# A gated cross-attention layer on one core: tile 0's first pass rewritten, and residual, statistics, maxima trip and weight rounding moved within the steps

## The chip, the cores and the metric

The kernel runs on one core of a Trainium2 chip. The time is device microseconds of one execution; lower is better. Engines are named as in the profile: PE (TensorE), PEld (its weight loads), DVE (VectorE), ACT (ScalarE), POOL (GpSimd) and SP (SyncE, which here only issues transfers). "SPq" and "ACTq" in a row mean the time in which that engine's queue issues a transfer.

## The reference

Sixteen samples of 64 channels by 256 positions go through a layer with a gated cross-attention and a gated feed-forward part. All inputs and outputs are float32.

```python
x = x + tanh(g_xattn[0]) * xattn(layernorm(x), ctx_2048, Wq, bq, Wk, bk, Wv, bv, Wo, bo)
x = x + tanh(g_ffn[0]) * ffn(layernorm(x), w_gating, w_linear)

# xattn: q = Wq x, k = Wk c, v = Wv c over the 64 channels; 8 heads of 8 channels,
# rotary on the first 4 channels of each head of q and k (positions 0..255),
# scores / sqrt(8), softmax over 256 positions, weighted sum of v, Wo
# ffn: operands rounded to e4m3 before each dot, bf16 out of each dot:
#   gelu(x w_gating[0]) * (x w_gating[1]), then w_linear; 256 -> 1024 -> 256
```

The layernorm is over the 256 positions.

## The kernel before, in words

**Tiles.** A tile is two samples: 64 channels of one sample on partitions 0 to 63, of the other on 64 to 127, 256 positions in the free dimension. There are 8 tiles (`TILES`), 8 heads (`H`). Nothing is scheduled by a planner: each engine's program is written out by hand, in one loop over steps k that `run_steps` drives, and semaphores tie them together. Every engine runs its own part of step k in program order.

**The pipeline.** Step k works on several tiles at once: it projects tile k+4 (`project`), splits tile k+3 (`split`), brings in tile k+2 (`bring`), computes raw scores and their maxima for tile k+1 (`maxima`), the shifted scores, their exponentials and the weighted sums for tile k (`exps`), the division, the output projection and the residual of tile k-1 (`finish`), and the second layernorm and its transposition for tile k-2 (`turned`). Steps -4 to -1 fill the pipeline; steps 0 to 7 carry exponentials.

**Project and split.** PE projects a tile into PSUM: `project_direct` (two parts, into `misc`) and `project_rotated`. ACT takes these out with the bias (`take_direct`: `rope_a` and the passed half of `qk`; `take_rotated`: `rope_b`). POOL multiplies by cosine and sine and adds (`rotate_by_cos`, `rotate_by_sin`), which completes `qk`. Float32 q and k are then split into three bfloat16 terms: ACT rounds `qk` to `parts[:, 0]` (`take_part0`), POOL subtracts (`split_first`, `left1`), ACT rounds the rest (`take_part1`), POOL subtracts again (`split_second`). Each term that is ready is written by SP to a DRAM buffer in the layout that the products need (`send_first`, `send_second`, `send_third`: eight writes in all), and `bring_in` reads the tile back in four transfers to `q_exp` and `k_exp`. There is one `parts` buffer: `take_part0` of a tile waits until all eight writes of the tile before have landed.

**Maxima and exponentials.** For each head j PE computes raw scores into one of three PSUM rings of two banks (`ring`), DVE reduces them to negated maxima (`reduce_max`). After four heads PE transposes the maxima, ACT rounds them (`take_max`), DVE computes the rest (`lower`), and SP carries both to two rows of `q_exp` (`max_trip`, one for each half of the heads). PE then computes the transposed scores with these rows included (`scores`), ACT takes the exponential, and PE does the weighted sums (`weigh`).

**Finish and second norm.** DVE divides in four pieces, PE projects (`out_projection`), ACT applies the gate (`take_y`), POOL adds the residual (`residual`), DVE takes statistics (`second_stats`, `second_moments`), POOL turns them into scale and shift (`second_norm`), ACT normalizes and rounds (`apply_second`), PE transposes (`turn_rows`) and ACT copies (`take_turned`).

**Feed-forward weights.** Three blocks of 1 MB are loaded on ACT's queue, DVE computes powers of two from them (`weight_powers`, in the fill), and POOL rounds each in two halves of two operations each (`add_weights`, `round_weights`), one half in each of steps 0 to 5. After the last step the feed-forward part runs over all tiles.

The values v are projected by PE (`project_v`) and copied by ACT (`take_v`) in steps -4 to -2; `v_bank` names their PSUM banks.

## Time and profile before

| | |
|---|---|
| median of three runs | 210.9 us (210.87, 210.90, 212.41) |
| the profiled execution's own time | 212.08 us |
| its span in the trace | 210.3 us |
| mean granted clock of TensorE | 0.855 |
| PE, DVE, ACT, POOL busy | 147.5, 145.4, 119.7, 89.2 us |
| first and last exponential start | 51.2 and 168.4 us |

The span runs from the first to the last recorded event. The profiled execution lies 1.8 us above its span and 1.2 us above the median of the timed runs. The page cuts the span into 40 slices of 5.26 us; each digit is a busy share in tenths.

### The profile page before, as it was taken

How to read it: one execution, taken by the hardware profiler on the slowest of the kernel's cores; microseconds unless marked ns; L12 is line 12 of the kernel's file. 1: busy time of each engine (PE TensorE's matmuls, PEld its weight loads, DVE VectorE, ACT ScalarE, POOL GpSimd, SP SyncE). 2: the span in 40 equal slices, each digit the busy share in tenths (PEclk: the TensorE clock that was granted, in tenths of full speed). 3: DMA queues.
4: the chain of work that ended last, by engine and by line, in shares of the span. 5: the costliest groups of instructions: out<-in, count | busy, mean ns of one | idle time of the engine just before them, and what ended most of it. 6: DMA issues, size and time to landing. Idle time of an engine off the chain costs nothing.

```text
span 210.3 us, 3790 instructions
## 1 busy us (share of the span) xinstructions
PE 147.5 (70%) x1361; PEld 70.4 (33%) x1364; DVE 145.4 (69%) x209; ACT 119.7 (57%) x201; POOL 89.2 (42%) x104
## 2 busy tenths in 40 slices
PE   0372288265987888895795796799797868569940
PEld 0150247012433333442352243234343323226630
DVE  6404698947577965974984985968995057956982
ACT  0253054033595973974974585457678896366911
POOL 7247348071366496397398267803012121300001
PEclk9998558855599997999999589559999999979985
DMA  4699977494492392491382292700000000000025
GB/s 98 192 344 291 290 172 139 76 194 106 94 169 46 73 184 49 96 189 21 82 189 39 55 202 48 142 13 0 2 5 3 0 3 0 2 0 0 3 50 150
DMA packets 22010, 20.03 MB, mean 95 GB/s; under 512 B 3132, under 2 KB 19644, under 8 KB 21992
## 3 DMA queue, kind: packets, MB, share of 16 engines
q1 hardware_dynamic: 19496, 15.85, 36.1%
q10 hardware_dynamic: 2448, 3.80, 6.3%
q8 instruction: 11, 0.18, 0.4%
q0 software_dynamic: 48, 0.13, 0.3%
q14 instruction: 7, 0.06, 0.1%
HBM read 12.31 MB, written 7.34 MB: 93 GB/s over the span
## 4 chain that ended last, share of the span: by engine, by line
PE 27%; issue 21%; SPq 12%; POOL 10%; DVE 9%; DMA 9%; ACT 9%; ACTq 1%; POOLq 1%
PE pv_ps L899 11%; PE ring L883 5%; DMA parts_dram<-parts 5%; DVE max_cols L714 5%; ACT probs L611 4%; SPq L328 4%; PE misc L833 3%; SPq L335 3%; PE ring L870 3%; PE misc L920 2%; POOL w_up L413 2%; SPq L359 2%; POOL w_sum L408 2%; DMA q_exp<-max_low 2%; DMA x_sb<-in_x 2%
## 5 line engine op out<-in xcount | busy, mean ns | idle before, releaser
L714 DVE TENSOR_REDUCE max_cols<-ring 128x4 f32<-128x1024 f32 x64 | 76.4, 1208 | 14.1 <-PE ring L870 13.8
L611 ACT ACTIVATE probs<-ring 128x1024 f32<-128x1024 f32 x64 | 64.7, 1020 | 28.0 <-PE ring L883 27.9
L899 PE MATMUL pv_ps<-probs,v_ext 128*32 128x256 f32 x512 | 38.4, 422 | 6.2 <-DVE o_t L731 3.4
L883 PE MATMUL ring<-q_exp,k_exp 50*128 50x256 bf16 x256 | 27.2, 297 | 10.0 <-DVE max_cols L714 5.6
L870 PE MATMUL ring<-k_exp,q_exp 48*128 48x256 bf16 x256 | 27.8, 304 | 6.5 <-ACT probs L611 2.9
L899 PEld LDWEIGHTS pv_ps<-probs,v_ext 128*32 128x32 f32 x512 | 14.7, 117 | 21.1 <-issue 9.6
L833 PE MATMUL misc<-xn_sb,w_proj 128*64 128x256 f32 x42 | 15.9, 506 | 7.9 <-DVE xn_sb L684 7.3
L422 POOL TENSOR_TENSOR left<-qk,parts 128x512 f32<-128x512 f32 x8 | 9.8, 1220 | 26.3 <-ACT parts L558 23.7
L458 POOL TENSOR_TENSOR x_sb<-x_sb,attn_y 128x256 f32<-128x256 f32 x8 | 5.8, 729 | 31.1 <-ACT attn_y L571 31.1
L883 PEld LDWEIGHTS ring<-q_exp,k_exp 50*128 50x128 bf16 x256 | 8.0, 97 | 32.2 <-DVE max_cols L714 13.6
L870 PEld LDWEIGHTS ring<-k_exp,q_exp 48*128 48x128 bf16 x256 | 12.2, 104 | 14.6 <-ACT probs L611 6.0
L427 POOL TENSOR_TENSOR parts<-left,parts 128x512 bf16<-128x512 f32 x8 | 9.4, 1177 | 16.1 <-ACT parts L562 16.1
L833 PE MATMUL misc<-ctx_sb,w_proj 128*64 128x256 f32 x42 | 16.0, 507 | 0.0
L749 DVE BATCH_NORM_STATS2 stats<-x_sb 128x6 f32<-128x256 f32 x8 | 3.4, 424 | 17.4 <-POOL x_sb L458 17.4
L408 POOL TENSOR_TENSOR w_sum<-w_stage,w_pow 128x1024 f32<-128x1024 f32 x6 | 14.1, 2348 | 0.0
L630 ACT ACTIVATE ctx_sb<-ring 128x512 bf16<-128x512 f32 x16 | 9.8, 611 | 5.8 <-PE ring L995 5.7
L852 PE MATMUL ring<-w_proj,ctx_sb 128*128 128x128 f32 x32 | 7.4, 414 | 6.7 <-DMA ctx_sb<-in_ctx 6.7
L995 PE MATMUL ring<-xn_t,w_gate 128*128 128x512 bf16 x29 | 9.4, 397 | 2.6 <-ACT xn_t L591 1.8
L909 PE MATMUL misc<-ident_f,max_cols 128*16 128x128 f32 x32 | 7.1, 307 | 5.5 <-ACT qk L533 4.3
L833 PEld LDWEIGHTS misc<-xn_sb,w_proj 128*64 128x64 f32 x42 | 6.0, 174 | 14.1 <-issue 13.6
L920 PE MATMUL misc<-o_norm,w_out 128*128 128x256 f32 x32 | 9.5, 422 | 1.6 <-DVE o_norm L744 1.6
L286 POOL DMA_DIRECT2D out<-x_sb x1 | 0.8, 828 | 22.6 <-DVE x_sb L804 22.6
(87 smaller groups left out, 242.4 us busy)
## 6 DMA issues: line engine op xcount, KB each, us to landing
q_exp<-parts_dram SPq DMA_DIRECT2D x16, 192.0 KB, 3.9
k_exp<-parts_dram SPq DMA_DIRECT2D x16, 192.0 KB, 4.5
w_stage<-in_w_gating ACTq DMA_DIRECT2D x2, 1024.0 KB, 8.7
parts_dram<-parts SPq DMA_DIRECT2D x32, 64.0 KB, 3.2
parts_dram<-parts SPq DMA_DIRECT2D x16, 96.0 KB, 2.3
parts_dram<-parts SPq DMA_DIRECT2D x8, 192.0 KB, 3.3
w_stage<-in_w_linear ACTq DMA_DIRECT2D x1, 1024.0 KB, 16.9
parts_dram<-parts SPq DMA_DIRECT2D x8, 128.0 KB, 2.7
```

Of the source, the lines that this page charges most:

```text
L408: nc.gpsimd.tensor_tensor(w_sum[:], half_of(w_stage[n], c), half_of(w_pow[n], c), ALU.add).then_inc(wts_sum, 1)
L422: nc.gpsimd.tensor_tensor(left1[:], qk[i % 2][:], parts[:, 0, :], ALU.subtract).then_inc(left_ready, 1)
L427: nc.gpsimd.tensor_tensor(parts[:, 2, :], left1[:], parts[:, 1, :], ALU.subtract).then_inc(part2_ready, 1)
L611: nc.scalar.activation(probs[:, j % 4].rearrange("p s r -> p (s r)"), ring_of("exp", k, j)[:], ACT.Exp, scale=SCORE_SCALE).then_inc(exp_do ...
L630: nc.scalar.activation(gelu_b[:, slot, at], ffn_ps[chunk][0], ACT.Gelu_apprx_tanh).then_inc(gelu_ready, 1)
L714: nc.vector.tensor_reduce(max_cols[:, half, :, 2 * h:2 * h + 2], ring_of("max", i, j)[:].rearrange("p (s c t) -> p s c t", s=S, c=KC), AX. ...
L833: mm = nc.tensor.matmul(dst[SIDE * n:SIDE * n + SIDE, :], w_proj[:, (2 * part + n) * SIDE:(2 * part + n + 1) * SIDE], src[:, cols(i, T)], ...
L870: mm = nc.tensor.matmul(dst[:, (s * KC + c) * T:(s * KC + c + 1) * T], q_exp[i % 3][side, j * T + c * P:j * T + (c + 1) * P], k_exp[i % 3] ...
L883: mm = nc.tensor.matmul(dst[:, (s * KC + c) * T:(s * KC + c + 1) * T], k_exp[i % 3][side, at + c * P:at + (c + 1) * P], q_exp[i % 3][side, ...
L899: mm = nc.tensor.matmul(pv_ps[32 * g:32 * g + 32, m * T:(m + 1) * T], v_ext[:, (i * KC + c) * S * H + s * H + 4 * m + 2 * j + hl, :], prob ...
L920: mm = nc.tensor.matmul(misc[:, 0:T], w_out[:, m, :], o_norm[:, m, :], start=(m == 0), stop=(m == 1))
L995: mm = nc.tensor.matmul(dst, w[:, c * HID + f * P:c * HID + (f + 1) * P], xn_t[:, half, c, :], start=(c == 0), stop=(c == KC - 1))
```

## The change

**The fill.** The steps -4 to -2 are gone; each engine has instead a piece of straight code ahead of step -1. Tile 0's rotation and both subtractions go from POOL to DVE, which reads PSUM directly with a fused operation (`by_cos`, `by_sin`), and the passed half of tile 0 goes to a bank of its own (`passed_bank`), so that PE projects both parts of tile 0 without a wait between them. ACT issues three of tile 0's eight part writes itself. There are now two `parts` buffers with a semaphore each. An activation on a constant loads ACT's table ahead of the gates. The rest of x and ctx is issued without the wait for the biases; the identity, the output weights and their bias are loaded on ACT's queue; of the three weight blocks the first is loaded early and the other two after tile 0 is back from DRAM. The values of tiles 0 to 5 are projected in the straight code, those of tiles 6 and 7 and the bias in step -1, into `pv_ps`.

**The steps.** POOL adds the residual ahead of `round_weights` (steps 2 and 3) and after both weight operations in steps 4 to 7, where no rotation is left; weight halves are done in steps 2 to 7. The powers of weight blocks 1 and 2 are computed on DVE in steps 3 and 5. `second_stats` and `second_norm` of tile k-1 no longer stand at the end of step k but near the beginning of step k+1, and `apply_second` moves from j == 2 to j == 4. On SP the first-half `max_trip` of tile k+1 stands ahead of `send_second` and `send_third`, five writes.

```diff
@@ memory and banks
-        parts = sb("parts", [P, 3, 2 * T], BF16)
+        parts = [sb(f"parts{p}", [P, 3, 2 * T], BF16) for p in range(2)]
-            for k in range(-4, TILES):
+            for k in range(-1, TILES):
+        def passed_bank(i):
+            return ring[0][:, 0:T] if i == 0 else misc[:, T:2 * T]
@@ SP
+            send_first(0)
+            send_third(0)
+            load_ones()
+            bring_in(0)
+            send_first(1)
+            send_second(1)
+            send_third(1)
             def step(k, project, split, bring, maxima, exps, finish, turned):
                 if exps:
                     max_trip(k, 1)
-                if bring and k < 0:
+                if bring:
                     bring_in(k + 2)
                 if split:
                     send_first(k + 3)
-                if bring and k >= 0:
-                    bring_in(k + 2)
+                if maxima:
+                    max_trip(k + 1, 0)
                 if split:
                     send_second(k + 3)
                     send_third(k + 3)
-                if maxima:
-                    max_trip(k + 1, 0)
@@ POOL
+            first_rstd(0, 0, 1)
+            first_rstd(1, 1, 2)
+            pool.wait_ge(b_loaded, 16 * B_DMAS)
+            rotate_by_cos(1)
+            rotate_by_sin(1)
+            split_first(1)
+            first_rstd(2, EARLY, TILES)
+            split_second(1)
+            rotate_by_cos(2)
+            rotate_by_sin(2)
                 if split:
                     split_first(k + 3)
+                if turned:
+                    second_norm(k - 2)
...
-                if k in range(6):
-                    add_weights(k // 2, k % 2)
+                if k >= 2:
+                    add_weights((k - 2) // 2, k % 2)
+                if k >= 4:
+                    round_weights((k - 2) // 2, k % 2)
                 if project:
                     rotate_by_sin(k + 4)
-                if k in range(6):
-                    round_weights(k // 2, k % 2)
                 if finish:
                     residual(k - 1)
-                    second_norm(k - 1)
+                if k in (2, 3):
+                    round_weights(0, k % 2)
@@ ACT
+            take_direct(0)
+            take_part0(0)
+            take_part1(0)
+            act.wait_ge(part1_ready, 1)
+            store_repeated(act, 0, 0, 3, 2, 1)
+            store_terms(act, 0, 1, 3, 2, 0)
+            take_direct(1)
+            take_rotated(1)
+            take_v(0)
+            take_part0(1)
+            take_v(1)
+            take_part1(1)
+            take_direct(2)
+            take_rotated(2)
+            for i in range(2, V_EARLY):
+                take_v(i)
+            act.wait_ge(expanded[0], EXPANDED)
+            load_weights(1)
+            load_weights(2)
@@ ACT, take_part0
-                wait(act, parts_stored, PARTS_STORED * i)
-                wait(act, part2_ready, i)
+                wait(act, parts_stored[i % 2], PARTS_STORED * (i // 2))
@@ DVE
+            dve.wait_ge(direct_done, 1)
+            nc.vector.scalar_tensor_tensor(by_cos[:], misc[:, 0:T], b_proj[:, 0:1], rope_sb[:, 0, :], ALU.add,
+                                           ALU.mult).then_inc(direct_taken, 1)
...
+            nc.vector.tensor_tensor(left1[:], qk[0][:], parts[0][:, 0, :], ALU.subtract).then_inc(left_ready, 1)
...
-            for n in range(3):
-                weight_powers(n)
+            weight_powers(0)
...
-                    if j == 7 and finish:
-                        second_stats(k - 1)
-                        second_moments(k - 1)
+                    if j == 6 and k in (3, 5):
+                        weight_powers(1 + (3, 5).index(k))
+                    if j == 1 and turned:
+                        second_stats(k - 2)
+                        second_moments(k - 2)
@@ PE
+            project_direct(0)
+            project_rotated(0)
+            pe.wait_ge(direct_taken, 2)
+            project_direct(1)
+            pe.wait_ge(rotated_taken, 1)
+            project_rotated(1)
+            project_v(0)
+            project_v(1)
+            pe.wait_ge(direct_taken, 4)
+            project_direct(2)
+            pe.wait_ge(rotated_taken, 2)
+            project_rotated(2)
+            for i in range(2, V_EARLY):
+                project_v(i)
```

On POOL, step 3 of the kernel before runs as follows (`x_sb` is the residual's operand, `spread` to `shift` belong to the second norm, `w_sum` and `w_up` to the weights):

```order
L422 TENSOR_TENSOR left<-qk,parts 128x512
L433 TENSOR_TENSOR by_cos<-rope_a,rope_sb 128x256
L427 TENSOR_TENSOR parts<-left,parts 128x512
L408 TENSOR_TENSOR w_sum<-w_stage,w_pow 128x1024
L438 TENSOR_TENSOR by_sin<-rope_b,rope_sb 128x256
L443 TENSOR_TENSOR qk<-by_cos,by_sin 128x256
L413 TENSOR_TENSOR w_up<-w_sum,w_pow 128x1024
L458 TENSOR_TENSOR x_sb<-x_sb,attn_y 128x256
L448 TENSOR_SCALAR spread<-moments 128x1
L449 TENSOR_SCALAR minus_mean<-moments 128x1
L452 TENSOR_TENSOR rstd<-spread,minus_half 128x1
L454 TENSOR_TENSOR shift<-minus_mean,rstd 128x1
```

The same step of the changed kernel:

```order
L430 TENSOR_TENSOR left<-qk,parts 128x512
L456 TENSOR_SCALAR spread<-moments 128x1
L457 TENSOR_SCALAR minus_mean<-moments 128x1
L460 TENSOR_TENSOR rstd<-spread,minus_half 128x1
L462 TENSOR_TENSOR shift<-minus_mean,rstd 128x1
L441 TENSOR_TENSOR by_cos<-rope_a,rope_sb 128x256
L435 TENSOR_TENSOR parts<-left,parts 128x512
L416 TENSOR_TENSOR w_sum<-w_stage,w_pow 128x1024
L446 TENSOR_TENSOR by_sin<-rope_b,rope_sb 128x256
L451 TENSOR_TENSOR qk<-by_cos,by_sin 128x256
L466 TENSOR_TENSOR x_sb<-x_sb,attn_y 128x256
L421 TENSOR_TENSOR w_gate<-w_sum,w_pow 128x1024
```

The residual now precedes the rounding, and the four small operations of the second norm stand near the head of the step, for the tile before.

On ACT, the fill of the kernel before from the first rounding of tile 0 to that of tile 2:

```order
L558 CAST parts<-qk 128x512
L529 ACTIVATE rope_a<-misc,b_proj 128x256
L533 ACTIVATE qk<-misc,b_proj 128x256
L562 CAST parts<-left 128x512
L539 ACTIVATE rope_b<-pv_ps,b_proj 128x256
L551 COPY v_ext<-ring 128x16x8 x4
L558 CAST parts<-qk 128x512
```

And of the changed kernel from tile 0's first rounding to the two late weight blocks:

```order
L581 CAST parts<-qk 128x512
L585 CAST parts<-left 128x512
L308 DMA parts_dram<-parts 64x2x256 x2
L301 DMA parts_dram<-parts 64x4x256
L553 ACTIVATE rope_a<-misc,b_proj 128x256
L557 ACTIVATE qk<-misc,b_proj 128x256
L563 ACTIVATE rope_b<-pv_ps,b_proj 128x256
L575 COPY v_ext<-ring 128x16x8 x2
L581 CAST parts<-qk 128x512
L575 COPY v_ext<-ring 128x16x8 x2
L585 CAST parts<-left 128x512
```

Both roundings of tile 0 now stand ahead of everything of tile 1, and three part writes stand between them and tile 1.

On SP, the end of a step of the kernel before (writes of the second and third terms, then the trip of the first-half maxima):

```order
L335 DMA parts_dram<-parts 64x2x256 x2
L328 DMA parts_dram<-parts 64x4x256
L328 DMA parts_dram<-parts 64x2x256
L328 DMA parts_dram<-parts 64x6x256
L321 DMA q_exp<-max_high 2x8x128
L321 DMA q_exp<-max_low 2x8x128
```

In the changed kernel:

```order
L338 DMA q_exp<-max_high 2x8x128
L338 DMA q_exp<-max_low 2x8x128
L308 DMA parts_dram<-parts 64x2x256 x2
L301 DMA parts_dram<-parts 64x4x256
L301 DMA parts_dram<-parts 64x2x256
L301 DMA parts_dram<-parts 64x6x256
```

The two rows of the trip have passed the five writes.

## Rows read from the trace of the kernel before

**Rows 1.** Timeline, fill up to 25 us: start, duration, engine, line, what

```profile
8.68 0.63 PE L833 MATMUL misc<-ctx_sb,w_proj 128*64 128x256 f32 x1
...
11.11 0.47 ACT L533 ACTIVATE qk<-misc,b_proj 128x256 f32<-128x256 f32 x1
...
15.10 0.63 ACT L558 CAST parts<-qk 128x512 bf16<-128x512 f32 x1
...
15.88 1.15 POOL L422 TENSOR_TENSOR left<-qk,parts 128x512 f32<-128x512 f32 x1 [0.94 <-ACT parts L558]
...
17.92 1.23 SPq L335 DMA_DIRECT2D parts_dram<-parts  x2
...
18.84 2.06 DVE L673 BATCH_NORM_STATS2 stats<-x_sb 128x6 f32<-128x256 f32 x6 [9.37 <-DMA x_sb<-in_x]
...
22.98 2.03 DVE L684 TENSOR_SCALAR xn_sb<-x_sb,moments,rstd 128x256 f32<-128x256 f32 x6 [1.46 <-POOL rstd L399]
```

**Rows 2.** Chain that ended last: writes of tiles 0 and 1 until landed

```profile
20.90 6.65 DMA parts_dram<-parts
...
36.71 4.34 DMA parts_dram<-parts
```

**Rows 3.** Timeline, fill from 25 us to the first exponential

```profile
30.73 3.26 PE L852 MATMUL ring<-w_proj,ctx_sb 128*128 128x128 f32 x16
...
33.85 1.70 POOL L438 TENSOR_TENSOR by_sin<-rope_b,rope_sb 128x256 f32<-128x256 f32 x1
...
35.45 0.83 PE L870 MATMUL ring<-k_exp,q_exp 48*128 48x256 bf16 x12 [0.50 <-ACT out_bias L519]
...
41.54 0.62 ACT L558 CAST parts<-qk 128x512 bf16<-128x512 f32 x1 [5.91 <-DMA parts_dram<-parts]
...
42.35 0.42 SPq L359 DMA_DIRECT2D k_exp<-parts_dram  x1
...
47.74 0.61 PE L870 MATMUL ring<-k_exp,q_exp 48*128 48x256 bf16 x4 [0.95 <-DMA k_exp<-parts_dram]
...
51.23 1.94 ACT L611 ACTIVATE probs<-ring 128x1024 f32<-128x1024 f32 x2 [1.44 <-PE ring L883]
```

**Rows 4.** Steps 0 to 7, each from first exponential: length, engines, clock, transfers

```profile
51.23:66.23 15.00, 12.60 (x132) 5.25 (x128) 10.16 (x10) 10.24 (x15) 8.42 (x7) 0.80 0.58 108
66.23:80.96 14.73, 12.22 (x152) 5.65 (x148) 10.41 (x12) 10.94 (x17) 10.18 (x9) 1.00 0.57 110
80.96:96.23 15.27, 14.01 (x154) 6.17 (x150) 12.14 (x16) 11.74 (x19) 10.04 (x12) 0.89 0.54 105
96.23:112.55 16.32, 12.38 (x154) 5.86 (x150) 12.14 (x16) 11.64 (x18) 11.08 (x13) 1.00 0.46 100
112.55:128.71 16.16, 13.02 (x142) 5.61 (x138) 12.35 (x16) 10.54 (x15) 9.24 (x11) 0.79 0.51 99
128.71:146.29 17.58, 14.64 (x138) 6.27 (x134) 14.26 (x19) 9.69 (x14) 7.74 (x11) 0.71 0.25 47
146.29:158.98 12.69, 10.60 (x134) 4.84 (x134) 11.30 (x16) 9.39 (x14) 1.93 (x6) 1.00 0.01 3
158.98:169.41 10.43, 8.36 (x101) 3.73 (x102) 3.10 (x7) 9.22 (x12) 1.95 (x6) 1.00 0.01 2
```

The columns are: stretch, its length, busy time and count of PE, PEld, DVE, ACT and POOL, the granted clock of PE, the DMA engines' share and GB/s.

**Rows 5.** Timeline, the boundary of steps 3 and 4: POOL, then DVE

```profile
110.44 2.35 POOL L413 TENSOR_TENSOR w_up<-w_sum,w_pow 128x1024 bf16<-128x1024 f32 x1
112.75 0.73 POOL L458 TENSOR_TENSOR x_sb<-x_sb,attn_y 128x256 f32<-128x256 f32 x1
...
113.51 0.43 DVE L749 BATCH_NORM_STATS2 stats<-x_sb 128x6 f32<-128x256 f32 x1 [3.18 <-POOL x_sb L458]
```

**Rows 6.** The waits, one line: total us, times, longest

```profile
DVE stats L749 <- POOL x_sb L458: 17.4, 5, 5.5
```

**Rows 7.** Timeline, PE behind the first-half trip of tile 1

```profile
65.80 0.39 PE L883 MATMUL ring<-q_exp,k_exp 50*128 50x256 bf16 x4 [1.15 <-DMA q_exp<-max_low]
```

**Rows 8.** Timeline, one of a weight block's two powers on DVE

```profile
26.76 1.23 DVE L693 TENSOR_SCALAR w_pow<-w_pow 128x2048 f32<-128x2048 f32 x1
```

More of the change, by code:

```diff
@@ L215, in flamingo_layer @@
         part2_ready = sem("part2_ready")
-        parts_stored = sem("parts_stored")
+        parts_stored = [sem(f"parts_stored{p}") for p in range(2)]
+        table_loaded = sem("table_loaded")
         expanded = [sem(f"expanded{p}") for p in range(2)]
@@ L287, in store, with store_terms, store_repeated @@
                           .rearrange("c (i t) -> c i t", t=T)).then_inc(stored, 16)
+        def store_terms(eng, i, of_k, first, count, part):
+            dst = parts_dram[i % 2, of_k][first:first + count].rearrange("a e d s h t -> (d s h) (a e) t")
+            src = parts[i % 2][SIDE * of_k:SIDE * of_k + SIDE, part:part + count, :]
+            eng.dma_start(dst, src.rearrange("p a (e t) -> p (a e) t", e=2)).then_inc(parts_stored[i % 2], 16)
+        def store_repeated(eng, i, of_k, first, count, part):
+            for e in range(2):
+                dst = parts_dram[i % 2, of_k][first:first + count, e].rearrange("a d s h t -> (d s h) a t")
+                src = parts[i % 2][SIDE * of_k:SIDE * of_k + SIDE, part:part + 1, e * T:(e + 1) * T]
+                eng.dma_start(dst, src.broadcast_to((SIDE, count, T))).then_inc(parts_stored[i % 2], 16)
         block = stack.enter_context(nc.Block())
@@ L614, in step @@
                         take_part0(k + 3)
-                    if j == 2 and turned:
+                    if j == 4 and turned:
                         apply_second(k - 2)
```

134 lines of the change are left out of this document (71 added, 63 removed).

## The prediction

> **What bounds the kernel now.** I read the page first: PE and DVE are busy for about 70% of the span, ACT for 57%, POOL for 42%, so no engine is the bound throughout, and what counts is which wait ends last in each stage. The first and the last exponential cut the span into three: 51.2 us of fill, 118.2 us of steps, and 41 us of feed-forward. The change touches the first two.
>
> *The fill* [rows 1 to 3]. Tile 0's products with the raw scores start at 35.45, the first exponential at 51.23. Two delays stand out. Before 35.45, tile 0 goes through ACT and POOL mixed with other work, its writes take 6.65 us from the last issue to landing [rows 2], since 3 MB of weights and the rest of x and ctx are on their way, and x itself is there only at 18.84. After 35.45, ACT waits 5.91 us for the writes of tile 1 before it may overwrite the one parts buffer [rows 3]; behind that rounding, in ACT's order, stand the takeouts of tile 3 and the maxima of tile 0.
>
> *The steps* [rows 4 to 7]. The reader should compare step 6, without projection, split or weights, 12.69 us, with steps 3 to 5, which take 16.3, 16.2 and 17.6 us though no engine but PE and, in step 5, DVE is busy for over 13 us. POOL rounds a weight half for 2.35 us, then adds the residual, and only then can DVE take statistics; DVE waits 3.18 us there [rows 5] and 17.4 us in five such waits [rows 6], with the next tile's maxima queued behind it. The granted clock is 1.00 in steps 1, 3, 6 and 7, but 0.89, 0.79 and 0.71 in steps 2, 4 and 5, where PE had waited for those maxima: it falls between its two levels, 2.4 and 1.2 GHz, and the following products run at half speed. So a stall costs its own time and some after it.
>
> **The fill, part by part.** Tile 0's direct parts end at 9.3 as before [rows 1]; the rotated part, half as much and now without a wait, ends at 10.4. DVE does the sine product, then the addition. Its 256-wide operations are not in the trace in this form; the normalizing ones are 0.34 each (six in 2.03), POOL's 0.73; I take 0.45, so `qk` is done at 11.4. ACT rounds in 0.63 (12.1), DVE subtracts 512 columns: between twice 0.34 and POOL's 1.15, I take 0.7, as DVE works on the same data as in those rows (12.9); ACT rounds again (13.6), DVE subtracts (14.4). Before, these two were at 17.9 and 19.2. ACT now issues three writes at 0.62 each (from the pair in 1.23), until 15.5. Only then does it serve tile 1: rope_a, passed half and rope_b at 0.47 less their overlap, 16.8; POOL's sine product and addition with a gap, 18.5; ACT's rounding 19.2; POOL's subtraction 20.4. Behind it POOL computes the scale for tiles 2 to 7, in about 1.4 us (DVE waited 1.46 for it), and DVE normalizes tile 2 by 22.3. x should be no cover or bar here: it is issued 1.3 us sooner and against one weight block in place of three, so it lands well before 18.84. PE projects tile 2 in 2.0 + 1.1 us (25.5) and then four tiles' values; 3.26 us before, with part of it at full clock [rows 3]; I take 3.8 after this much idle time. Tile 0's maxima start at 29.3 in place of 35.45.
>
> Is tile 0 back by then? Its last write is issued at 15.7; with 4.3 to 6.65 us to land [rows 2], reads issued in 1.7 us and 5.0 us until usable (last issue ends 42.8, PE goes on at 47.74, [rows 3]), it is back at 27 to 29. It is hidden, just.
>
> From the first product to the first exponential it took 15.8 us before. Eight reductions of 1.2 us are 9.8, the trip and the start 1.7; the rest, 4.3, is the parts wait, which two buffers remove. What comes in is PE's values of tiles 6 and 7 and their copies on ACT between the maxima, 0.8 us each. So 13.1 us, and the first exponential at 42.4. Tile 1 is needed at 39.4: SP issues its eight writes behind tile 0's reads, 20.8 to 25.8, landing 4.34, reads 1.7, 5.0: 36.8. The two late weight blocks are issued at about 30 and compete with these reads; that eats the 2.6 us of slack before it costs. **Fill: 8.8 us less**, between 5 (landings of 6.65 us for tiles 0 and 1 and slow reads) and 11 (ACT and PE catch up at full clock).
>
> The earlier table load, identity and output weights cost ACT some 2 us of issue at a time when it waits for PE anyway; if tile 0 were ready sooner they would be on the path.
>
> **The steps, part by part.** The statistics of a tile are needed only for its transposition at j == 7 of the step after; moved to j == 1 of that step they wait for nothing, since the residual was added up to 3 us before. The residual itself goes out of the way of 2.35 us in steps 2 and 3; in steps 4 to 7 it is behind 4.7 us of weights, but nobody waits for it until the next step. What is late next is the balance of the engines. Step 1 has full clock and lost only at its end about 1.3 us to the first of the five waits, so 13.4; step 0 lost 1.15 us to the first-half trip [rows 7], which now passes five writes, 3.1 us of issue. With POOL, ACT and DVE each at 11 to 12.5 us of work in steps 2 and 3, I do not go below step 1's figure. My lengths: step 0 14.0, step 1 13.8, step 2 14.0, step 3 14.8, step 4 12.9, step 5 14.6, step 6 12.7, step 7 10.4; together 107.2 against 118.2. Steps 4 and 5 stand on step 6's 12.69; steps 3 and 5 get two powers of 1.23 us each on DVE [rows 8], of which I count 1 and 2 us on the path. **Steps: 11 us less**, between 5 and 13.
>
> What SP moves: the five writes of tile k+3 leave 1.1 us or more later, waiting for the trip's maxima. They are read back only in the next step.
>
> One rule speaks against the moved powers. POOL's sine product took 1.70 us beside a power on DVE in the fill and 0.73 us elsewhere. The Trainium skill says why (GPSIMD Engine Reference, the table at its head): POOL shares its SBUF interfaces with VectorE, and contends with VectorE instructions in a 2-port mode or with two SBUF inputs. By it the four powers moved into steps 3 and 5 would stretch POOL's work by up to 1 us each; the time would then be 2 to 4 us more if POOL were on the path there, and nothing if not.
>
> I count nothing for that, as POOL's residual has room until the next step.
>
> The feed-forward part keeps its 41 us: its order is the same, and the last weight half is rounded in step 7, where POOL has 2 us of work in 10.4.
>
> **The sum.** Against the profiled execution: 212.1 - 8.8 - 11.0 = 192.3 us. It lay 1.2 us above the median, so the forecast is 191.1 us.
>
> **Rivals.** (a) *The fill turns into a wait for transfers.* If tile 1 is held up by the late weight blocks and by landings of 6.65 us, its reads end at 42 to 44 and the first exponential comes at 46 to 47: 4 to 5 us gained in place of 8.8, 195 to 196 us. For it: transfers were at full share from 10 to 26 us. Against: 2 MB less is queued at that time.
>
> (b) *The steps stay at 15 us,* because PE, ACT and DVE interlock anyway: six steps at 15 plus 23.1 is 113.1, 5 us gained, 197 us. For it: steps 0 and 1 took 15.0 and 14.7 with at most one of these waits. Against: the half clock in 4 and 5 goes too.
>
> (c) *SP's chain becomes the bound, and the kernel slower.* A step's first-half trip, five writes (3.1 us), their landing, four reads (1.7), three writes of the next tile (1.9) and the trip again (1.1) form a ring now, since the writes stand behind the trip. Its period is 7.8 us plus the landing. At 3.3 to 6.65 us of landing that is 11 to 14.5, under or at the step. It decides from 6.2 us on; at 10.7 us of landing, the steps 0 to 4 would take 18.5 us each, 23 us more than I forecast, 214 us. No landing in the steps is near that, as the DMA share is 0.5.
>
> (d) *Better*: fill 11, steps 13, 187 us.
>
> That the change does not do what it says can be excluded for the parts buffer and the order on POOL, which the program shows.
>
> **How the numbers follow.** Forecast (187.5 to 195) 0.70; (a) 0.12; (b) 0.11; (d) 0.05; (c) 0.02. The range 186 to 198.5 takes in the forecast, (a), (b) and (d) but their ends. About 1% (2 us) is what a measurement of this kernel can tell from no change. All cases but (c) lie over 2 us below 210.9; with a little for a mixture of (a), (b) and unseen stalls that brings it back: faster 0.96, within 1% 0.02, slower 0.02.
>
> **What would show it.** In the trace after: first exponential near 42.4, tile 0's first raw scores near 29.3; no DVE wait for the residual at the steps' ends; granted clock near 1.00 from step 1 on; steps of 13 to 15 us, the eight together near 107. It would be wrong if PE waits for q_exp or k_exp from DRAM in the fill or in steps 0 to 4, or if the clock stays at half after the fill.

## The result: faster, and less than forecast

The changed kernel takes 199.26 us (median of four, 198.44 to 199.91) against 210.88 us: a ratio of 0.945, 95% interval 0.940 to 0.949. The forecast was 191.1 us with a range of 186 to 198.5, so the direction was right and the size was not; the time lies just outside the range. The profiled execution took 199.91 us with a span of 198.1 us, so 1.8 us lie around the span as before, and the spans can be compared: 12.2 us less. Executions of one kernel differ together with their granted clock (the late loads below took 191.7 to 200.6 us at mean clocks of 0.94 to 0.87), so the ratios leave out executions over 1.5% above the fastest of their kernel, while the medians take in all.

Where the 12.2 us come from is read from four marks.

| from the traces, us | before | forecast | after |
|---|---|---|---|
| tile 0's first raw scores | 35.45 | 29.3 | 31.01 |
| first exponential | 51.23 | 42.4 | 45.23 |
| the eight steps together | 118.2 | 107.2 | 111.5 |
| behind the steps, to the end of the span | 40.9 | 41 | 41.3 |

The fill gave 6.0 us in place of 8.8, the steps 6.7 in place of 11.0, and the feed-forward part lost 0.4.

The timeline of the fill after the change, where the columns are as in [rows 1]:

```profile
9.81 0.43 DVE L716 BATCH_NORM_STATS2 stats<-x_sb 128x6 f32<-128x256 f32 x1 [2.62 <-DMA x_sb<-in_x]
...
12.03 0.48 DVE L750 SCALAR_TENSOR_TENSOR by_sin<-pv_ps,b_proj,rope_sb 128x256 f32<-128x256 f32 x1
...
13.79 0.69 DVE L757 TENSOR_TENSOR left<-qk,parts 128x512 f32<-128x512 f32 x1 [0.75 <-ACT parts L581]
...
31.01 0.39 PE L941 MATMUL ring<-k_exp,q_exp 48*128 48x256 bf16 x4
...
32.71 0.57 SPq L363 DMA_DIRECT2D k_exp<-parts_dram  x1
...
41.90 0.61 PE L941 MATMUL ring<-k_exp,q_exp 48*128 48x256 bf16 x4 [2.94 <-DMA k_exp<-parts_dram]
...
44.59 0.61 PE L954 MATMUL ring<-q_exp,k_exp 50*128 50x256 bf16 x4 [1.55 <-issue]
...
45.23 1.94 ACT L658 ACTIVATE probs<-ring 128x1024 f32<-128x1024 f32 x2 [1.90 <-PE ring L954]
```

The costs taken for DVE hold: 0.48 for the fused operation (0.45 forecast), 0.69 for 512 columns (0.7). But tile 1's x, for which DVE waits in its program order ahead of tile 0's rotation, comes 2.2 us later than before, at 9.81; and tile 1's reads, issued by 33.28, are usable only at 41.90, 8.6 us later, where [rows 3] had 5.0. PE waits 2.94 us for them, in front of the transposition of tile 0's second-half maxima, and stands for another 1.55 us ahead of the first shifted scores, for which the profile names no releaser. The parts wait of [rows 3], 5.91 us on ACT, is gone.

These marks differ between runs with the same fill. In the twelve runs below that load the first weight block and x as here, tile 1's x is taken at 7.53 to 9.21 and tile 0's first raw scores start at 28.9 to 30.0, round the forecast 29.3; in this profile both are the latest. The first exponential comes at 43.4 to 45.9 wherever the two late weight blocks are loaded as here.

The eight steps after, each from its first exponential, columns as in [rows 4]:

```profile
45.23:59.07 13.84, 12.36 (x128) 5.07 (x124) 9.60 (x9) 10.16 (x15) 4.50 (x5) 0.80 0.47 106
59.07:72.24 13.17, 12.15 (x148) 5.63 (x148) 11.74 (x15) 10.73 (x18) 5.16 (x6) 1.00 0.59 132
72.24:85.75 13.51, 12.42 (x150) 5.78 (x150) 12.12 (x17) 11.54 (x19) 9.18 (x12) 1.00 0.56 123
85.75:101.23 15.48, 12.46 (x154) 5.97 (x154) 15.08 (x19) 11.76 (x19) 12.92 (x13) 1.00 0.43 104
101.23:115.44 14.21, 13.03 (x138) 5.49 (x134) 12.29 (x17) 10.34 (x15) 9.48 (x9) 0.76 0.48 106
115.44:130.94 15.50, 10.93 (x142) 5.24 (x142) 15.36 (x19) 9.63 (x14) 8.68 (x9) 1.00 0.31 61
130.94:144.74 13.80, 11.81 (x134) 5.08 (x130) 11.77 (x16) 9.59 (x13) 6.68 (x7) 0.88 0.01 3
144.74:156.75 12.01, 10.11 (x102) 4.34 (x102) 3.61 (x9) 9.23 (x12) 7.47 (x10) 0.86 0.01 2
```

Steps 0 to 2 are as forecast or better (40.5 us for 41.8). Steps 3 to 7 take 71.0 us where 65.4 were forecast. In steps 3 and 5, which carry the moved powers, DVE is busy for 15.1 and 15.4 us, 3 us more than in step 2; in steps 4, 6 and 7 the clock is granted at full only in part. The boundary of steps 3 and 4 shows both, in the timeline:

```profile
96.09 1.45 DVE L733 TENSOR_SCALAR w_pow<-w_stage 128x2048 int32<-128x2048 int32 x1
...
96.41 1.72 POOL L446 TENSOR_TENSOR by_sin<-rope_b,rope_sb 128x256 f32<-128x256 f32 x1
...
97.58 1.63 DVE L736 TENSOR_SCALAR w_pow<-w_pow 128x2048 f32<-128x2048 f32 x1
...
99.13 2.34 DVE L776 TENSOR_REDUCE max_cols<-ring 128x4 f32<-128x1024 f32 x2
...
100.49 0.38 PE L980 MATMUL misc<-ident_f,max_cols 128*16 128x128 f32 x2 [2.11 <-DVE max_cols L776]
...
108.14 1.02 ACT L658 ACTIVATE probs<-ring 128x1024 f32<-128x1024 f32 x1 [2.48 <-PE ring L954]
```

Two powers hold DVE for 3.1 us. Behind them come the eighth reduction of tile 4 and the first of tile 5 (the pair at 99.13). PE, whose next transposition needs the eighth, has nothing for 2.1 us, and its clock is at half of 2.4 GHz from 102 to 109 us. The reader should see that the waits of [rows 6] have gone from the steps' ends and that another stall of the same kind stands in two of those places.

### The profile page after: what moved, and what is told of

It reads as the page before. It is cut to its first block, busy times and chain, and to the rows that moved or that the text cites. A ratio compares the mean times of both kernels' runs of the same rounds, so it can differ in the third digit from the quotient of the medians.

```text
span 198.1 us, 3782 instructions
## 1 busy us (share of the span) xinstructions
PE 143.1 (72%) x1364; PEld 69.3 (35%) x1364; DVE 148.4 (75%) x214; ACT 118.5 (60%) x200; POOL 86.6 (44%) x99
## 4 chain that ended last, share of the span: by engine, by line
PE 33%; issue 19%; DVE 19%; DMA 12%; ACT 8%; SPq 5%; POOL 1%; ACTq 1%; POOLq 0%; DVEq 0%
PE pv_ps L970 15%; DVE max_cols L776 10%; ACT probs L658 6%; PE ring L954 6%; PE ring L941 5%; DMA k_exp<-parts_dram 5%; DMA parts_dram<-parts 4%; PE misc L991 4%; DMA x_sb<-in_x 3%; DVE o_t L793 2%; PE misc L900 2%; SPq L317 2%; SPq L363 1%; DVE w_pow L733 1%; SPq L308 1%
## 5 line engine op out<-in xcount | busy, mean ns | idle before, releaser
L776 DVE TENSOR_REDUCE max_cols<-ring 128x4 f32<-128x1024 f32 x64 | 76.6, 1207 | 14.0 <-PE ring L941 13.7
L970 PE MATMUL pv_ps<-probs,v_ext 128*32 128x256 f32 x512 | 37.4, 413 | 6.3 <-DVE o_t L793 4.3
L941 PE MATMUL ring<-k_exp,q_exp 48*128 48x256 bf16 x256 | 26.7, 291 | 7.4 <-ACT probs L658 4.3
L900 PE MATMUL misc<-xn_sb,w_proj 128*64 128x256 f32 x40 | 14.5, 483 | 18.1 <-DVE xn_sb L727 15.4
L970 PEld LDWEIGHTS pv_ps<-probs,v_ext 128*32 128x32 f32 x512 | 14.6, 115 | 20.7 <-issue 10.4
L430 POOL TENSOR_TENSOR left<-qk,parts 128x512 f32<-128x512 f32 x7 | 8.1, 1158 | 24.7 <-ACT parts L581 16.1
L941 PEld LDWEIGHTS ring<-k_exp,q_exp 48*128 48x128 bf16 x256 | 11.2, 99 | 15.0 <-ACT probs L658 8.8
L900 PE MATMUL misc<-ctx_sb,w_proj 128*64 128x256 f32 x40 | 14.6, 485 | 0.0
L416 POOL TENSOR_TENSOR w_sum<-w_stage,w_pow 128x1024 f32<-128x1024 f32 x6 | 14.2, 2359 | 0.0
L466 POOL TENSOR_TENSOR x_sb<-x_sb,attn_y 128x256 f32<-128x256 f32 x8 | 6.9, 857 | 13.7 <-ACT attn_y L594 13.7
L435 POOL TENSOR_TENSOR parts<-left,parts 128x512 bf16<-128x512 f32 x7 | 8.1, 1162 | 9.6 <-ACT parts L585 9.6
L1081 PE MATMUL ring<-xn_t,w_gate 128*128 128x512 bf16 x32 | 10.4, 411 | 2.3 <-ACT xn_t L614 1.8
L1081 PE MATMUL ring<-xn_t,w_up 128*128 128x512 bf16 x32 | 10.4, 410 | 0.0
L850 DVE TENSOR_TENSOR w_stage<-ctx_sb 128x1024 bf16<-128x1024 bf16 x8 | 5.5, 684 | 5.5 <-ACT ctx_sb L675 5.5
## 6 DMA issues: line engine op xcount, KB each, us to landing
w_stage<-in_w_linear ACTq DMA_DIRECT2D x1, 1024.0 KB, 13.1
```

The source lines that it names most:

```text
L416: nc.gpsimd.tensor_tensor(w_sum[:], half_of(w_stage[n], c), half_of(w_pow[n], c), ALU.add).then_inc(wts_sum, 1)
L430: nc.gpsimd.tensor_tensor(left1[:], qk[i % 2][:], parts[i % 2][:, 0, :], ALU.subtract).then_inc(left_ready, 1)
L435: nc.gpsimd.tensor_tensor(parts[i % 2][:, 2, :], left1[:], parts[i % 2][:, 1, :], ALU.subtract).then_inc(part2_ready, 1)
L776: nc.vector.tensor_reduce(max_cols[:, half, :, 2 * h:2 * h + 2], ring_of("max", i, j)[:].rearrange("p (s c t) -> p s c t", s=S, c=KC), AX. ...
L900: mm = nc.tensor.matmul(dst[SIDE * n:SIDE * n + SIDE, :], w_proj[:, (2 * part + n) * SIDE:(2 * part + n + 1) * SIDE], src[:, cols(i, T)], ...
L941: mm = nc.tensor.matmul(dst[:, (s * KC + c) * T:(s * KC + c + 1) * T], q_exp[i % 3][side, j * T + c * P:j * T + (c + 1) * P], k_exp[i % 3] ...
```

## Experiments

The kernel before ran on the same chip with each group. The changed kernel was not among them, so small differences from it are better read by the ratios than by the medians. Lengths of steps come from each run's profiled execution.

| run | median, us | ratio to before, 95% interval | first exponential | eight steps |
|---|---|---|---|---|
| changed kernel | 199.26 | 0.945 (0.940 to 0.949) | 45.2 | 111.5 |
| steps alone | 201.15 | 0.943 (0.934 to 0.951) | 52.0 | 106.1 |
| fill alone | 210.63 | 0.992 (0.987 to 0.996) | 45.9 | 121.0 |
| no powers of blocks 1, 2 | 190.19 | 0.896 (0.890 to 0.902) | 44.1 | 104.9 |
| late loads | 195.18 | 0.907 (0.899 to 0.916) | 41.0 | 115.9 |
| powers in halves | 201.27 | 0.955 (0.947 to 0.962) | 44.7 | 112.7 |
| first block behind x | 199.67 | 0.936 (0.924 to 0.948) | 44.1 | 109.2 |
| trip behind the writes | 200.59 | 0.949 (0.939 to 0.958) | 45.9 | 110.0 |
| late loads, powers in steps 0, 7 | 194.55 | 0.925 (0.917 to 0.933) | 40.5 | 107.2 |
| halves in POOL's gaps | 194.49 | 0.923 (0.918 to 0.928) | 44.0 | 107.2 |
| late loads and gaps | 191.46 | 0.911 (0.906 to 0.916) | 40.8 | 109.9 |
| late loads, no powers | 188.51 | 0.896 (0.889 to 0.902) | 40.8 | 103.4 |
| statistics back | 198.50 | 0.941 (0.935 to 0.948) | 43.4 | 110.8 |
| residual back | 199.88 | 0.943 (0.930 to 0.956) | 44.8 | 111.4 |
| both back | 204.16 | 0.966 (0.959 to 0.973) | 43.8 | 117.0 |

**The two halves of the change.** The steps' new order on the old fill, with all powers where they were. The diff is cut; the residual goes ahead of `round_weights`, the statistics of tile k-2 to j == 1 and, from step 0 on, `max_trip` ahead of `send_second` and `send_third`, as in the changed kernel, while `bring_in` stays behind `send_first`:

```diff
 # kernel before, in the steps only
+                if turned:
+                    second_norm(k - 2)
-                if k in range(6):
-                    add_weights(k // 2, k % 2)
...
+                if k >= 2:
+                    add_weights((k - 2) // 2, k % 2)
...
```

> The fill of the kernel before, with the changed order in the steps only (residual ahead of rounding, statistics a step later, trip ahead of the five writes, POOL's weight halves in steps 2 to 7); the three power blocks stay in the fill. My theory, that the late statistics were what cost in the steps and that the moved powers give some of it back: first exponential at 51, steps together near 108 against 118.2, time about 201 us. Rival, that PE, ACT and DVE interlock at 14 us and more per step whatever the order: steps no less than 111.5 as in the changed kernel, time 204 us or more.

Measured: 201.15 us, the steps together 106.1 us: 13.2 to 13.7 us for steps 2 to 6 at full clock. PE, ACT and DVE can go through a step in that time, so their interlock is not what holds it at 15 us. And the new fill with the old steps (the diff is cut, it shows only the powers):

```diff
 # changed kernel, steps as before; the powers in steps 1 and 3
-                    if j == 6 and k in (3, 5):
-                        weight_powers(1 + (3, 5).index(k))
+                    if j == 6 and k in (1, 3):
+                        weight_powers(1 + (1, 3).index(k))
```

> The new fill with the old order in the steps; the powers of blocks 1 and 2 stand in steps 1 and 3, where the old weight schedule needs them. If the two halves of the change add, the first exponential stays at 45.2 and the steps take 118 plus 2 to 5 for the powers: 206 to 209 us. Rival, that what the fill saves is given back later whatever the steps do: as before, 211 us.

Measured: 210.63 us. The first exponential comes 5.3 us sooner, the steps take 121.0 us, 2.8 more than before, and what lies behind them 42.1 in place of 40.9; so the gain of the fill is there, and three quarters of it are given back. By the median it is 1.2 us, within 1% of no change. The steps' half alone gives as much as the whole change (0.943 to 0.945). What upsets the balance is seen in the next run: the new fill puts two power blocks off into the steps.

**The powers.**

```diff
-                    if j == 6 and k in (3, 5):
-                        weight_powers(1 + (3, 5).index(k))
...
-                nc.gpsimd.tensor_tensor(w_sum[:], half_of(w_stage[n], c), half_of(w_pow[n], c),
+                nc.gpsimd.tensor_tensor(w_sum[:], half_of(w_stage[n], c), half_of(w_pow[0], c),
...
-                                        half_of(w_pow[n], c), ALU.subtract).then_inc(wts_ready, 1)
+                                        half_of(w_pow[0], c), ALU.subtract).then_inc(wts_ready, 1)
```

> The changed kernel without the powers of weight blocks 1 and 2: POOL uses block 0's powers for all three, so this part of the rounding is not computed. Theory, the powers in one piece near the end of steps 3 and 5 hold up the maxima by 2.5 to 3.1 us each and the products after them run at half clock: steps 3 to 6 fall from 15.5, 14.2, 15.5, 13.8 to about 13.5, 12.9, 12.7, 12.7, time 192 to 195 us. Rival, that they lie in slack and the steps are bound by the interlock of the engines: under 2 us, 197.5 us or more.

Measured: 190.19 us, 9 us under the changed kernel; by the ratios it is 10. Steps 3 to 7 take 13.5, 12.9, 14.0, 13.1 and 10.4 us, 63.9 together against 71.0; the first exponential is 1.1 us sooner, which is within what it varies by. Four operations that take 5.9 us together cost 7 us in the steps. In the old fill the same four took 7.1 us, since POOL's work stretched three of them, but DVE still waited 0.90 us for PE behind them:

```profile
31.14 2.17 DVE L690 TENSOR_SCALAR w_pow<-w_stage 128x2048 int32<-128x2048 int32 x1
...
35.88 5.75 DVE L714 TENSOR_REDUCE max_cols<-ring 128x4 f32<-128x1024 f32 x5 [0.90 <-PE ring L870]
```

So the old fill had room for them; no run here keeps them in the new one. The windows of steps 3, 4 and 6 of this run:

```profile
85.13:98.65 13.52, 12.42 (x150) 5.78 (x150) 12.13 (x17) 11.54 (x20) 10.95 (x13) 1.00 0.55 119
98.65:111.50 12.85, 10.84 (x138) 4.96 (x138) 12.03 (x17) 10.32 (x16) 9.70 (x9) 1.00 0.53 117
...
125.47:138.59 13.12, 10.65 (x134) 4.82 (x134) 11.66 (x16) 9.42 (x14) 6.68 (x7) 1.00 0.01 3
```

Is it their length in one piece?

```diff
-                    if j == 6 and k in (3, 5):
-                        weight_powers(1 + (3, 5).index(k))
+                    if k in (3, 4, 5, 6) and j in (2, 6):
+                        power_half(1 + (k - 3) // 2, (k - 3) % 2, j // 4)
```

> The changed kernel with each power block cut into two column halves of two operations, one operation at j == 2 and one at j == 6 of steps 3 to 6; same work, no operation over about 0.7 us. Theory, it is the 3 us in one piece at the steps' end that lets PE run dry and then lose its clock: most of the 7 us that leaving the powers out gave come back, steps 3 to 7 near 66 in place of 71, 194 us. Rival, that the DVE work itself is the price, wherever it stands: steps 3 to 7 at 69 or more, 197.5 us or more.

Measured: 201.27 us; the theory, that the 3 us in one piece are the price, falls. The timeline of DVE in step 5 of this run shows why, and that of POOL beside it:

```profile
116.74 2.37 DVE L743 TENSOR_SCALAR w_pow<-w_stage 128x1024 int32<-128x1024 int32 x1
119.03 1.21 DVE L787 TENSOR_REDUCE max_cols<-ring 128x4 f32<-128x1024 f32 x1
120.16 1.42 DVE L812 TENSOR_TENSOR o_t<-o_t,inv_sum 128x256 f32<-128x256 f32 x1
...
116.20 2.36 POOL L416 TENSOR_TENSOR w_sum<-w_stage,w_pow 128x1024 f32<-128x1024 f32 x1
118.63 2.67 POOL L421 TENSOR_TENSOR w_up<-w_sum,w_pow 128x1024 bf16<-128x1024 f32 x1
...
125.81 0.67 DVE L747 TENSOR_SCALAR w_pow<-w_pow 128x1024 f32<-128x1024 f32 x1
```

A half power that began 0.5 us into POOL's weight addition took 2.37 us, 0.5 us past that addition's end; the next, with POOL idle for most of it, took 0.67. These are the two different operations of a power; the first kind also took 0.67 with POOL idle, in the run with the powers in steps 0 and 7. The division behind it, 0.41 elsewhere, took 1.42 beside POOL's rounding; in the changed kernel it took 1.02 beside POOL's weight addition. So what stretches is DVE's operation, by its place relative to POOL. The same pieces in other places:

```diff
+                    if k in (3, 4) and j in (2, 3):
+                        power_half(1, k - 3, j - 2)
+                    if k in (5, 6) and j in (4, 5):
+                        power_half(2, k - 5, j - 4)
```

> The four half powers of the run with halves, same work, in other places: block 1's at j == 2 and 3 of steps 3 and 4, block 2's at j == 4 and 5 of steps 5 and 6, where POOL was idle in the trace. Theory now: a power on DVE waits for the operation that POOL has under way, 2.37 us beside a 2.36 us weight addition against 0.67 alone, so the place relative to POOL is the price: no power over 0.9 us, steps 3 to 7 near 66, 195 us. Rival, that the places within DVE's own order matter and not POOL: no better than the run with halves, 200 us.

Measured: 194.49 us. No half power is over 0.86 us. In steps 5 and 6:

```profile
121.28 0.81 DVE L743 TENSOR_SCALAR w_pow<-w_stage 128x1024 int32<-128x1024 int32 x1
123.14 0.68 DVE L747 TENSOR_SCALAR w_pow<-w_pow 128x1024 f32<-128x1024 f32 x1
135.19 0.81 DVE L743 TENSOR_SCALAR w_pow<-w_stage 128x1024 int32<-128x1024 int32 x1
137.06 0.68 DVE L747 TENSOR_SCALAR w_pow<-w_pow 128x1024 f32<-128x1024 f32 x1
```

The same work in the same four steps, 6.8 us less than in the run with halves by its place alone; against the changed kernel it is 4.8, about half of the powers' 9. The move changed two things at once, the place relative to POOL and the place in DVE's own order, where half of the pieces had stood at j == 6, in front of the eighth reduction. The step windows part them. Steps 4, 5 and 6, first of the run with halves, then of this one:

```profile
99.05:112.58 13.53, 10.81 (x142) 5.25 (x142) 13.43 (x19) 10.59 (x16) 10.38 (x9) 1.00 0.49 105
112.58:128.79 16.21, 12.10 (x138) 5.31 (x134) 15.78 (x19) 9.66 (x14) 7.88 (x9) 0.89 0.27 63
128.79:147.02 18.23, 13.30 (x134) 5.88 (x134) 15.15 (x18) 9.73 (x15) 6.93 (x7) 0.81 0.01 2
```

```profile
98.94:112.93 13.99, 12.23 (x138) 5.53 (x138) 13.38 (x19) 10.37 (x16) 9.49 (x9) 0.88 0.47 103
112.93:126.98 14.05, 11.00 (x142) 5.24 (x142) 13.95 (x19) 9.74 (x15) 7.62 (x9) 1.00 0.33 71
126.98:140.89 13.91, 10.63 (x138) 4.82 (x138) 12.96 (x19) 9.75 (x13) 6.80 (x7) 1.00 0.01 3
```

In steps 3 and 4 the halves at j == 2 and 6 took 0.67 to 0.86 us each, and these steps (14.33 and 13.53 us) are no longer than with the pieces elsewhere (14.94 and 13.99). The loss lies in steps 5 and 6, where one half each took 2.37 us. So it is POOL and not j == 6. The 4.3 us by which this run is over the one without powers may be their own time, on an engine that is busy for 12 of 13.5 us; this is argued, no run shows it.

**The late loads.**

```diff
-            load_weights(1)
-            load_weights(2)
+                    if j == 3 and k in (0, 1):
+                        load_weights(k + 1)
```

> The changed kernel with the loads of weight blocks 1 and 2 issued in steps 0 and 1 in place of the fill. Theory, they compete with tile 1's reads, which took 8.6 us from the last issue and kept PE waiting 2.9 us for k_exp: first exponential 2.5 to 3.5 us sooner than 45.2, time 196 us. Rival, that tile 1's reads are slow by themselves, or late for another reason: first exponential within 1 us of 45.2, time 199 us.

Measured: 195.18 us, ratio 0.907. The ratio rests on two executions, of 191.71 and 193.75 us, and the profile is of another, of 200.62 us; so the fill is read from it and its 115.9 us of steps (with 15.7 and 18.4 us for steps 4 and 6, at clocks of 0.67 and 0.72) say nothing of the gain. The first exponential comes at 40.98, 4.25 sooner; in the three other runs with late loads it comes at 40.5 to 40.8, against 43.4 to 45.9 without. PE's wait in the fill, in this run's timeline:

```profile
33.73 0.67 SPq L363 DMA_DIRECT2D k_exp<-parts_dram  x1
...
38.22 0.39 PE L941 MATMUL ring<-k_exp,q_exp 48*128 48x256 bf16 x4 [0.73 <-DMA k_exp<-parts_dram]
```

Tile 1's reads take 3.8 us from the end of issue to use in place of 8.6, though issued 1.1 us later, and 3.8 to 4.2 us in the three others.

The other suspect in the fill:

```diff
+            act.wait_ge(x_early[1], 32)
             load_weights(0)
```

> The changed kernel with ACT's queue waiting for tile 1's x before it issues the first weight block, as in the kernel before. Theory, tile 1's x came at 9.8 in place of 7.6 because this block was issued at 5.3, ahead of it in the transfer engines: x at 7.6 to 8, tile 0's first rounding 1.5 us sooner than 13.07, first exponential 1 to 2 us sooner than 45.2, 198 us. Rival, that the rest of x and ctx, issued at 5.85 without its wait, is what delays it: x of tile 1 still past 9, time 199 us.

Measured: 199.67 us, executions from 196.2 to 204.5. Tile 1's x is taken at 8.52 against 9.81, but at 7.53 to 9.21 also in the twelve runs that load the first block as the changed kernel does, so the arrival varies by over 2 us by itself. The x of tiles 2 to 7 is taken at 14.56, where it was 17.28. Neither could show in the time: tile 0's first raw scores start at 30.05 all the same, and PE then waits 4.16 us for tile 1's reads. Whether the first block delays tile 1's x stays open.

**Together.** Both at once: the two loads at the head of steps 0 and 1, block 1's powers in step 0, block 2's in step 7, and POOL rounds block 2's two halves in step 7 and behind the loop (this last part is left out of the diff):

```diff
+                    if j == 0 and k in (0, 1):
+                        load_weights(k + 1)
+                    if k == 0 and j >= 4:
+                        power_half(1, (j - 4) // 2, j % 2)
+                    if k == TILES - 1 and j < 4:
+                        power_half(2, j // 2, j % 2)
```

> The changed kernel with both causes mended: weight blocks 1 and 2 are loaded in steps 0 and 1, block 1's powers stand in four pieces in step 0 (DVE busy 9.6 of 13.8 us), block 2's in step 7 (3.6 of 12.0), its rounding in step 7 and behind it. Theory: first exponential at 41, steps near 105, 188 us. Rival, that the clock finds another gap or that block 2's rounding is late for the feed-forward part, which then grows by over 1 us: 191 us or more.

Measured: 194.55 us. The fill gives what it should (40.5), and the steps take 107.2, not 105. What lies behind the steps grew to 43.3 us from 41.3. One us of it is the same contention: the weight addition of block 2's second half runs on POOL from 148.95 to 151.30, DVE's last division begins beside it and takes 1.50 us where the run below without powers has 0.42, and PE waits 2.63 us for it where that run has 1.55:

```profile
150.08 1.50 DVE L817 TENSOR_TENSOR o_t<-o_t,inv_sum 128x256 f32<-128x256 f32 x1
...
152.47 1.10 PE L1009 MATMUL misc<-o_norm,w_out 128*128 128x256 f32 x4 [2.63 <-DVE o_norm L822]
```

The better combination is the late loads, at j == 3 of steps 0 and 1, with the gaps:

> As the run before it, and the loads of blocks 1 and 2 in steps 0 and 1. If the two causes are apart, their gains add: first exponential at 41, steps near 106, 190 to 191 us. Rival, that the sooner start is lost to a gap and half clock later: 194 us or more.

Measured: 191.46 us (191.26 to 193.79), ratio 0.911, the fastest complete kernel here, 7.8 us under the changed kernel. And the late loads with the kernel that leaves out the powers of blocks 1 and 2:

> Late loads of blocks 1 and 2 and no powers of theirs (POOL uses block 0's; that part of the rounding is not computed). If the late loads are worth 3 to 4 us and the powers 9, and they add: first exponential at 41, steps at 105, 186 to 187 us. Rival, that they share a part, since PE's idle time in the fill and in the steps sets one clock: 189 us or more.

Measured: 188.51 us. From no powers (190.19) the late loads give 1.7 us more where the first exponential comes 3.3 us sooner; from gaps (194.49) they give 3.0. So they add in part; what the late loads are worth is 1.7 to 3.0 us in these pairs, and more by the ratio of the run by itself, which rests on two executions. The three us between this run and the one before it are what the powers still cost in the best places tried.

**The trip and the two moves.**

```diff
                 if split:
                     send_second(k + 3)
                     send_third(k + 3)
+                if maxima:
+                    max_trip(k + 1, 0)
```

> The changed kernel with the first-half trip back behind the five writes. By the prediction step 0 lost 1.15 us to it and the others next to nothing: steps 0 and 1 longer by 0.5 to 1.2 us, 200 to 201 us. Rival, that the trip was hidden and its place is worth nothing: steps within 0.2 us, 199 us.

Measured: 200.59 us. Step 0 takes 15.05 us against 13.84, step 1 12.94 against 13.17, the others about as before. Step 0 varies from 13.3 to 14.4 us in the runs with the trip ahead of the writes and no powers in this step, and takes 15.15 in the fill alone, where the trip is also behind them. So its place is worth about 1 us in step 0, as forecast; the time itself (0.949 to 0.945) does not tell it.

The statistics at j == 7 of step k, the residual as changed:

```diff
-                    if j == 1 and turned:
-                        second_stats(k - 2)
-                        second_moments(k - 2)
+                    if j == 7 and finish:
+                        second_stats(k - 1)
+                        second_moments(k - 1)
```

> The changed kernel with the second layernorm's statistics back at j == 7 of step k, the rest as changed. By the prediction it is this place that lets the residual be late: in steps 4 to 7 the residual stands behind 4.7 us of weights, so DVE waits for it again and the steps lose 3 to 6 us: 202 to 205 us. Rival, that the residual ahead of rounding was enough: within 1 us of 199.3.

Measured: 198.50 us; the prediction's step that named the late statistics as the cure falls. The residual behind the rounding, the statistics late:

```diff
-                if k >= 4:
-                    round_weights((k - 2) // 2, k % 2)
                 if project:
                     rotate_by_sin(k + 4)
+                if k >= 2:
+                    round_weights((k - 2) // 2, k % 2)
                 if finish:
                     residual(k - 1)
-                if k in (2, 3):
-                    round_weights(0, k % 2)
```

> The changed kernel with the residual again behind add_weights, the sine rotation and round_weights in every step; the statistics stay in the next step. If the late statistics alone are enough cover, nobody waits for the later residual: 199 us, within 1. Rival, that the residual's place is what freed DVE and the late statistics nothing: the waits for x_sb come back and the time is 203 us or more.

And both edits in one kernel:

> Residual behind the rounding and statistics at j == 7, both as before, the weight halves still in steps 2 to 7. If either move alone is enough, as the run with the statistics back says, only this one brings the waits of DVE for x_sb back (over 10 us in all) and costs 4 to 8 us: 203 to 207 us. Rival, that neither was the cause and the gain came from the trip, the parts buffers or the moved weight halves: 200 us.

Measured: 199.88 and 204.16 us. Either move alone is enough; without both, 4.9 us are lost, with steps 3, 4 and 5 at 19.4, 16.8 and 16.5 us. They are not all that the steps gained: the steps take 111.5 us in the changed kernel, 117.0 without both moves and 121.0 with the whole old order (fill alone). The last 4 us lie with the trip, the steps in which weights are rounded and those of the powers, which no run parts. The waits for the residual, one line each: of the run with both back, of the run with the statistics back, and of the changed kernel, where what is left is the one behind the last step's scores. All of them have that one, of 4.9 to 7.1 us; without it 6.3 us stand in three waits with both back and 3.4 in three with the statistics back.

```profile
DVE stats L809 <- POOL x_sb L466: 11.1, 4, 4.9
```

```profile
DVE stats L811 <- POOL x_sb L466: 8.3, 4, 4.9
```

```profile
DVE stats L811 <- POOL x_sb L466: 7.1, 1, 7.1
```

## Why the prediction was wrong

**What bounded the kernel: right in the main.** With the steps' order alone the eight steps fell by 12.1 us (118.2 to 106.1), and by 13.3 with the new fill and no late powers, where the prediction without its 3 us for them had 14; in the first of these the clock stayed at full from step 1 on, as the half clock was said to go with the stalls. DVE's wait for the residual accounts for 5.5 us of it, by the run with both moves back. Of the 17.4 us of such waits [rows 6], 5.5 come behind the last step's scores and were not to be had.

**The step that failed: "steps 3 and 5 get two powers of 1.23 us each on DVE [rows 8], of which I count 1 and 2 us on the path."** They cost 7.1 us in steps 3 to 7, 4.1 more than was counted, which is nearly the whole miss of 4.3 in the steps; in the time they cost 9. Three things went into it. The duration 1.23 us [rows 8] was read from a power beside which POOL had nothing; in step 3 the pair takes 3.1 us, and the trace of the kernel before has powers of 2.06 and 2.17 us beside POOL in its fill. The slack assumed was not there: DVE had 12.1 of 13.5 us of work, and behind j == 6 stands the eighth reduction, for which PE's transposition waits. And the stall of PE brings its half clock back, which was in the argument for the gain and not in the price: step 4 takes 14.2 us against 12.9 without the powers, step 6 13.8 against 13.1. The row that told of it was [rows 3], POOL's sine product at 1.70. It was read as a risk for POOL, which had room, and set at nothing; that DVE would be held too was not asked. By the Trainium skill (GPSIMD Engine Reference, section 1, Specifications) POOL shares its SBUF interfaces with VectorE and contends with VectorE instructions in a 2-port mode or with two SBUF inputs. The traces agree for the division, which has two such inputs (0.41 and 1.42 us), and for the powers if they run in such a mode, which no trace shows; and the wait goes both ways.

**The fill: the term of 8.8 us was mis-sized, it measured 6.0.** The path was the right one and its operation costs held. What missed is rival (a), in part: the 5.0 us until tile 1's reads are usable were taken from a moment at which no weight block was loading, and the sentence that the late blocks eat the 2.6 us of slack before they cost was too kind. The reads took 3.6 us more, and with the blocks moved the first exponential comes at 41.0, sooner than the 42.4 forecast. The Trainium skill (DMA: Bandwidth & Descriptors, "Issuing engines are not separate DMA queues") has transfers of all issuing engines interleave on the same 16 engines; 8.6 us against 3.8 agrees. Tile 1's x, of which the prediction says nothing, came 2.2 us late in this one profile and with it the first raw scores, 1.7 us behind the forecast; the twelve other runs have them within 0.7 us of it. The x of tiles 2 to 7, said to land well before 18.84, was taken at 17.28, and at 16.6 to 18.6 in those runs; it was no bar, as DVE then waited 3.25 us for POOL's scale, and with that x at 14.56 (first block behind x) tile 2 is normalized at 22.38, where the late loads have it at 22.36.

**The statistics: half right.** That nobody waits for the residual once they are late holds (199.9 us with the residual back). That this move is needed does not; the residual's place in steps 2 and 3 alone does as much.

**The trip: right,** about 1 us in step 0 and nothing elsewhere. **Rival (b)**, steps of 15 us by interlock, is excluded by the 13.2 to 13.7 us of steps 2 to 6 with the steps' order alone. **Rival (c)**, SP's ring, did not appear: steps 0 to 2 are shorter than before, with the trip where it is.

**The range** was built from cases that miss singly. Fill and steps missed together, by 2.8 and 4.3 us, and the upper end took in only one. Another 0.4 us lie behind the steps, and 0.5 in the profiled execution, which this time lay 0.7 and not 1.2 us above the median.

## What to carry to other kernels

Work that is put off from a fill into a loop must be priced with the engine's free time there, with what POOL does beside it at that moment, and with what stands behind it in program order; a cheap operation in front of the one that releases the matmuls can cost their half clock too. If it must go there, cut it and put the pieces where the other engine is idle: the same work in the same steps was 6.8 us cheaper. A large load issued when the next small reads are on the path is better issued a step later, however early its data could be had.

## What the runs showed of the hardware

- A DVE power of 1024 columns, 0.67 us with POOL idle, took 2.37 us when begun 0.5 us into a 2.36 us POOL addition; POOL's next operation took 2.67 in place of 2.35. A DVE product of two SBUF operands went from 0.41 to 1.42 us beside POOL. DVE's reductions from PSUM kept 1.2 us beside the same POOL work.
- PE was busy for 0.9 us of the three from 98 to 101 us, in which it waited 2.1 us for a reduction. The granted clock was 1.00 there, fell to half at 102 and came back at 109; in the run without powers step 4 ran at 1.00 throughout.
- Reads of 0.79 MB in four transfers took 3.8 us from the end of issue to use (3.8 to 4.2 in three more runs), and 8.6 us with 2 MB of another queue issued at the same time.
